# Row maxima of the fourth head pair beside the first half's exponentials, and causal masks by 64-row matmuls

## The diff under test

The maxima of the fourth pair (`LATE_MAXIMA = (3,)`) leave the steps ahead of the attended halves. They are taken in side flows that run beside `attend_first`, one head and query tile after the other through bank 3 of each lane, from plain scores by a reduction of one bank; without a mask no difference stack is built for that pair. Its split and transposed rows follow in the same side flow and are stacked before `attend_turn2`. The 128-row identity matmul that added a causal mask becomes two of 64 rows: the upper and the lower half of the mask come from the identity and the anti-identity. Several waits are merged with the instruction behind them or swapped in order, and the turns of all five engines are new.

```diff
+LATE_MAXIMA = (3,)
...
-    "max_rows": {"max_stacked1": 32, "bank3": 1},
-    "attend_first": {"multiplied": 3, "bank1": 8},
+    "attend_first": {"multiplied": 3, "bank1": 8, "bank3": 2 * NT * len(LATE_MAXIMA) + 1, "max_parts": 1, "max_stacked1": 32},
...
-        stacks = [("stack" if causal else "stack_diff", a2) for a2 in range(LANE_PAIRS)]
-        largest = [("row_max" if causal else "row_max_diff", (a2, causal)) for a2 in range(LANE_PAIRS)]
-        part = stacks[:2] + [largest[0], stacks[2], largest[1], ("max_split", (0, causal)), stacks[3], largest[2]]
-        part += [("max_rows_first", 0), largest[3], ("max_split", (1, causal)), ("max_rows", 1)]
+        stacks = [("stack" if causal or a2 in LATE_MAXIMA else "stack_diff", a2) for a2 in range(LANE_PAIRS)]
+        largest = [("row_max" if causal else "row_max_diff", (a2, causal)) for a2 in range(LANE_PAIRS) if a2 not in LATE_MAXIMA]
+        part = stacks[:2] + [largest[0], stacks[2], largest[1], ("max_split", (0, causal)), stacks[3]] + largest[2:]
+        part += [("max_rows_first", 0)]
...
+        def mask_scores(outs, upright, flipped):
+
+            for ones_at, mask in ((identb, upright), (antib, flipped)):
+                for par, to in outs:
+                    last = pe.matmul(to, ones_at[half(par), :], mask[half(par), :], start=False, stop=ones_at is antib)
+            return last
...
                 if causal:
-                    for par in range(2):
-                        last = pe.matmul(bank(s, 2 * k + par)[:, qt * P:n], identb[:, :], mask_qb[:, :], start=False, stop=True)
+                    last = mask_scores([(par, bank(s, 2 * k + par)[:, qt * P:n]) for par in range(2)], mask_qb, mask_qf)
...
+        LATE_FILLS = tuple(itertools.product(LATE_MAXIMA, QUERY_ORDER, range(2)))
+
+        def late_max_t(c, s, arg):
+            causal = arg[1]
+            for i, (a2, qt, par) in enumerate(LATE_FILLS):
+                n = (qt + 1) * P if causal else T
+                yield
+                c.wait_free(3, i)
+                last = pe.matmul(bank(s, 3)[:, 0:n], q_stack(s)[half(par), a2, qt * P:(qt + 1) * P], k_stack(s)[half(par), a2, 0:n],
+                                 start=True, stop=not causal)
+                if causal:
+                    last = mask_scores([(par, bank(s, 3)[:, qt * P:n])], mask_qb, mask_qf)
+                last.then_inc(c.fills(3), 1)
+            yield from max_rows_t(c, s, 1)
+
+        def late_max_v(c, s, arg):
+            causal = arg[1]
+            for i, (a2, qt, par) in enumerate(LATE_FILLS):
+                n = (qt + 1) * P if causal else T
+                yield
+                v.wait_ge(c.filled(3), c.fill(3, i))
+                v.tensor_reduce(minus_max(s)[:, qt, par, a2:a2 + 1], bank(s, 3)[:, 0:n], AXX, ALU.max,
+                                negate=causal).then_inc(c.drains(3), 1)
+            yield from max_split_v(c, s, (1, causal))
...
                     if causal:
-                        for par in range(2):
-                            last = pe.matmul(bank(s, par)[:, 0:P], identb[:, :], mask_kb[:, :], start=False, stop=True)
+                        last = mask_scores([(par, bank(s, par)[:, 0:P]) for par in range(2)], mask_kb, mask_kf)
...
+                if q == 0:
+                    pe.wait_ge(c.drained(3), c.fill_past(3))
...
-        SIDE = {"sync": {}, "gpsimd": {"gram": gram_p}, "tensor": {"gram": gram_t},
+        SIDE = {"sync": {}, "gpsimd": {"gram": gram_p}, "tensor": {"gram": gram_t, "attend_first": late_max_t},
...
+                "vector": {"prepare": prepare_v, "gram": gram_v, "attend_first": late_max_v, "moe0_in": lambda c, s, arg: router_v(c, s, 0, False),
```

The merged waits look like this one, where the wait for a semaphore that used to be a step of its own now follows the engine's own wait:

```diff
-            yield from c.after(v.scalar_tensor_tensor(delta, ar(s, XB, 1024), 0.0, e, ALU.max, ALU.subtract))
-            yield
-            v.wait_ge(c.sem("softplus_part"), c.nth("softplus_part", 3))
+            yield from c.after(v.scalar_tensor_tensor(delta, ar(s, XB, 1024), 0.0, e, ALU.max, ALU.subtract),
+                               c.sem("softplus_part"), c.nth("softplus_part", 3))
```

More of the change, by code:

```diff
@@ L3 @@
 from contextlib import ExitStack
+import itertools
 import numpy as np
@@ L158 @@
[L158 to L161, removed]
@@ L171 @@
-    "tensor":
[L172 to L180, removed]
+        "011010110110002120220320023310103110110023020011111321010101010010011010101010110100100011101100001011001011101022133221"
@@ new lines @@
+        "101111012131313131131312121213100020103030303100000020001321212020101000001100110100110101010111011111010101001111000010"
+        "010001101100000001100011100000011101212021202020002002102002300101000001113101301131112112111312310033203113331310031111"
+        "011010011110001111111100111011001010101010000000001101111111111000000000001000001010100011110100111010011010110101001010"
+        "101010001010101010101010101010101110000111101100101001100101101011101101100010111011110101100101000110000003223232323232"
@@ new lines @@
+        "322322233323301101100101110101000130323222332232323322333232322010100110010100000000100111111011100100000001110111011111"
+        "011010010010111001110001101101010010010011123232233232323222223333301100011010010011101100010101101010110101101101100010"
+        "110110101110110010010001100003223232323232322322323233310011100011101101000133022333322233233223322322312200101100110010"
+        "00001111101",
+    "scalar":
+        "210010001011100200122110321000030130011321300111303221131211001111100100010110000100101101100110110001111001100001100110"
+        "101231111101010001010010100100011101100011100111011100000110001021003000110001111010111011011110011110110111010000000001"
+        "101110100000100011011011001010110110011101110010100011011110000100111100100001010101012031010101010110010101010011010103"
+        "210100103100201011100111000010010010100111001000101101010110001111111000010011111011010010101010102010130101010101010110"
+        "101010101010101101010111011100101000101110101000101111000100011010101203101010101010110100101010100101031001010110012001"
+        "13121001001100111000100110101010010110100110100100111",
@@ new lines @@
+    "tensor":
+        "010100121103021223020031311032030131123232231010101110100010010000110101011100110110011001110010100011010010011101001101"
+        "010011011101100011111111101000001100100000010011010101100101100110101111110111000000001111110000010001010011000001000111"
+        "111100000000010110110111010111110110011111011001111101101110110000000000001111111001000101000100100100100011110010101100"
+        "110101101010010011001101011001101010111101010101001011011011000011001101100100030123223230231023231023101231001100101101"
+        "001101001101001100101101001010110011100010010110010010100011011010001110100110010001100001010100110101010010000111011001"
+        "100101110001111111110000010010011111110100101010010110100111010101001110010100211323232032312302132013020011013001100101"
+        "101001110010110010110001101101010100101101101010110111101100010100101011100101001010110011001003202321321320312320312031"
+        "120130011001011001011001011001011001101100001010101110100110001001010111100010010111100010110100101001010101000110110011"
+        "000011100101001110111000110011000111",
@@ L181 @@
     "gpsimd":
-        "011023101001100101110010100101011010010100110001110001011000110101101001",
+        "011023110100100011010011100101011010010100110001110001011000111001101001",
 }
@@ L300, in fill_past, with after @@
         return self.base.get(f"bank{b}", 0) - back
-    def after(self, ins):
+    def after(self, ins, sem=None, value=None):
         self.own["n"] += 1
@@ L307, in after @@
         yield
+        if sem is not None:
+            self.eng.wait_ge(sem, value)
         self.eng.wait_ge(self.own["sem"], end)
@@ L349, in network @@
         mask_qb = sb("mask_qb", [P, P], BF16)
+        antib = sb("antib", [P, P], BF16)
+        mask_kf = sb("mask_kf", [P, P], BF16)
+        mask_qf = sb("mask_qf", [P, P], BF16)
         sel8b = sb("sel8b", [3 * E, E], BF16)
@@ L597, in mamba_in_s @@
             yield
+            a.wait_ge(c.filled(0), c.fill(0))
             a.wait_ge(setup["weights_loaded"], 16)
-            a.wait_ge(c.filled(0), c.fill(0))
             a.activation(xl(s), bank(s, 0)[:, :], ACT.Identity, bias=w("ln_b", s, 1), scale=w("ln_w", s, 1)).then_inc(c.drains(0), 1)
@@ L618, in mamba_dir_t @@
             last.then_inc(c.fills(0), 1)
-            yield
-            pe.wait_ge(c.drained(0), c.fill(0, 1))
             for h in range(2):
@@ L623, in mamba_dir_t @@
                 c.wait_free(2 + h, 1)
+                pe.wait_ge(c.drained(0), c.fill(0, 1))
                 pe.matmul(bank(s, 2 + h)[:, :], w("W_dt", s * DI + h * P, P)[0:RK, :],
@@ L695, in mamba_dir_v @@
             yield
+            v.wait_ge(c.drained(1), c.fill(1))
             v.wait_ge(setup["halved"], 2)
[L697 to L701, removed]
```

(78 more changed lines are left out.)

43 lines of the change are left out of this document (9 added, 34 removed).

## The program it belongs to

```python
# inside _L1_ffn_ref, called twice (no mask)
scores = jnp.einsum('bhqd,bhkd->bhqk', q, k) / jnp.sqrt(jnp.float32(HD))
attn_w = jax.nn.softmax(scores, axis=-1)
ctx = jnp.einsum('bhqk,bhkd->bhqd', attn_w, v)
# inside _L1_attn_b_ref, called once between the two
causal = jnp.triu(jnp.ones((s, s), dtype=bool), k=1)
scores = jnp.where(causal[None, None], -jnp.inf, scores)
attn = jax.nn.softmax(scores, axis=-1)
out = jnp.einsum('bhqk,bhkd->bhqd', attn, v)
```

## Baseline

| | us |
|---|---|
| median of 3 runs | 770.78 |
| lowest to highest | 765.96 to 774.33 |
| profiled execution, span of the slowest core | 765.1 |
| spans of all cores in it | 754.2 to 765.1 |
| PE busy | 631.5 (83%) |
| VectorE (DVE) busy | 447.0 (58%) |
| ScalarE (ACT) busy | 428.1 (56%) |

### Its profile

The page is one execution under the profiler, slowest core; times in us unless marked ns, Lnnn a source line. Parts: engine busy times, 40 slices in busy tenths (PEclk is TensorE's granted clock), DMA queues, the critical chain, the costliest instruction groups (busy, mean ns, idle before and its releaser), DMA issues.

```text
span 765.1 us, 12115 instructions; the slowest of 8 cores (754.2 to 765.1 us)
## 1 busy us (share of the span) xinstructions
PE 631.5 (83%) x4162; PEld 420.4 (55%) x4162; DVE 447.0 (58%) x1480; ACT 428.1 (56%) x845; POOL 108.6 (14%) x98
## 2 busy tenths in 40 slices
PE   3795887888798889795876879997889887788996
PEld 1455777764486458573641138984532364115996
DVE  2852977867768787887695033137880379204314
ACT  1778999921363146341478946542136457895542
POOL 1200888844001000100000000000000000000000
PEclk9765778888699999997896999999977999699998
DMA  9910252400000000100000000000000000000000
GB/s 278 321 66 33 59 110 72 121 28 1 0 1 1 1 0 2 29 2 1 1 1 3 1 1 1 1 1 27 2 3 2 1 1 2 3 1 0 1 1 16
DMA packets 8372, 22.93 MB, mean 30 GB/s; under 512 B 936, under 2 KB 3384, under 8 KB 7928
## 3 DMA queue, kind: packets, MB, share of 16 engines
q1 hardware_dynamic: 6888, 10.11, 5.4%
q10 hardware_dynamic: 1424, 12.04, 4.9%
HBM read 21.60 MB, written 0.39 MB: 29 GB/s over the span
## 4 chain that ended last, share of the span: by engine, by line
PE 53%; DVE 18%; ACT 17%; issue 5%; POOL 3%; DMA 3%; ACTq 0%; DVEq 0%; SPq 0%; POOLq 0%
PE bank L2104 7%; PE bank L2091 7%; PE bank L1492 5%; ACT arena L1990 5%; PE bank L1941 4%; ACT arena L804 4%; PE bank L1224 4%; DVE arena L1853 4%; ACT arena L810 3%; PE bank L1234 3%; POOL arena L829 3%; PE bank L1917 2%; PE bank L495 2%; DVE arena L1198 2%; DMA arena<-rows_dram 1%
## 5 line engine op out<-in xcount | busy, mean ns | idle before, releaser
L456 POOL TENSOR_TENSOR small<-small,mhalf 128x2 f32<-128x2 f32 x30 | 21.1, 706 | 579.6 <-DVE small L443 579.6
L1990 ACT ACTIVATE arena<-bank 128x1024 f32<-128x1024 f32 (+3 forms) x96 | 82.3, 919 | 14.7 <-PE bank L1921 8.8
L829 POOL TENSOR_TENSOR arena<-arena 128x1024 f32<-128x1024 f32 x32 | 74.7, 2366 | 53.1 <-DVE arena L822 44.7
L2120 ACT ACTIVATE arena<-bank,weights 128x256 f32<-128x256 f32 x128 | 54.1, 473 | 48.8 <-PE bank L2091 48.6
L822 DVE TENSOR_TENSOR_SCAN arena<-arena,bank 128x1024 f32<-128x1024 f32 x32 | 71.0, 2271 | 16.2 <-PE bank L769 16.2
L2104 PEld LDWEIGHTS bank<-weights,arena 128*128 128x128 f32 x512 | 65.2, 191 | 3.7 <-issue 0.8
L2104 PE MATMUL bank<-weights,arena 128*128 128x128 f32 x512 | 65.9, 274 | 0.6 <-DVE arena L2134 0.6
L2091 PE MATMUL bank<-arena,weights 128*128 128x256 f32 x256 | 65.4, 382 | 1.2 <-ACT arena L2120 1.1
L1492 PE MATMUL bank<-arena,weights 128*128 128x256 bf16 (+1 forms) x480 | 55.5, 266 | 10.4 <-issue 5.5
L1965 DVE RECIPROCAL arena<-bank 128x16 f32<-128x16 f32 x12 | 3.1, 258 | 103.6 <-PE bank L1950 103.6
L2134 DVE SCALAR_TENSOR_TENSOR arena<-bank,arena 128x128 f32<-128x128 f32 x64 | 19.4, 346 | 71.1 <-PE bank L2104 70.9
(11 more groups left out here) (323 smaller groups left out, 1163.7 us busy)
## 6 DMA issues: line engine op xcount, KB each, us to landing
arena<-rows_dram SPq DMA_DIRECT2D x32, 256.0 KB, 4.2
weights<-in_wts ACTq DMA_DIRECT2D x1, 6612.0 KB, 33.6
consts<-in_consts ACTq DMA_DIRECT2D x1, 1256.5 KB, 15.3
weights<-in_wts ACTq DMA_DIRECT2D x1, 1032.0 KB, 12.5
arena<-in_tables SPq DMA_DIRECT2D x8, 128.0 KB, 2.2
weights<-in_wts ACTq DMA_DIRECT2D x1, 960.0 KB, 10.0
rows<-in_rows ACTq DMA_DIRECT2D x1, 896.0 KB, 35.4
weights<-in_wts ACTq DMA_DIRECT2D x1, 609.0 KB, 7.6
```

What stands on the lines that cost most here:

```text
L829: g.tensor_tensor(BX(s, n), BX(s, n), CB(s, n).unsqueeze(1).to_broadcast([P, 2, T]), ALU.mult).then_inc(c.raises("state_c"), 1)
L1990: a.activation(quad_probs(s, kt, two, n), both_banks(s, 0, n), ACT.Exp, scale=SCORE_SCALE).then_inc(c.drains(1), 1)
L2120: a.activation(h1(s, e, j), lane_bank(s, j % 2), ACT.Gelu, bias=w("be1", e * 4 + j, 1)).then_inc(c.drains(j % 2), 1)
```

## Expected

VectorE's row maxima were taken to bound the stretch ahead of the attended half, with PE nearly as busy in the causal attention, then ScalarE's exponentials; -20 + 9 + 2 = -9 us gave 761.5 us, between 748 and 774 us.

## On the chip

Faster: a run takes 1.3% less time than it did.

The changed kernel takes 758.86 us (median of four executions, 755.92 to 762.44), the kernel before 772.56 us in the same comparison (median of four, 765.96 to 820.94). The ratio is 0.9872, with a 95% interval from 0.9822 to 0.9921: about 1.3% faster; the forecast was 761.5 us. The profiled execution has a span of 754.0 us on its slowest core. On those the median core takes 750.8 us after (30 cores). The cores of the kernel before are on record only for the executions taken beside the experiments, where the median core takes 761.2 us (43 cores), so a difference from 750.8 us is one between two comparisons.

A forecast was written before the change was run, and what follows sets the result against it.

The forecast's parts named there:

- the one that the prediction put first: Ahead of the attended halves: taking the fourth pair's row maxima out of that stretch brings 20 us off the path.
- Masks and merged waits: 2 us lost: Causal masks and waits: split masks double 128 matmuls of 0.24 us, half the rows each; with merged waits, 2 us lost.
- 20 us come off ahead of the exponentials: Ahead of the attended halves: VectorE's row maxima shrink by about 7.5 us per non-causal attention, 5 in the causal one.
- 9 us are given back beside the exponentials: First halves' exponentials: the moved work costs about 3 us in each of three attentions, as PE lacks slack.
- PE's missing room: First halves: 7.2 us of extra score matmuls against 4.4 us slack; causal, 5 us of scores and masks against 2.4.
- The way to the other side: First halves: one-bank fills hold PE while ScalarE starves; 27 us given back, about 780 us; chance 0.14 slower by over 1%.

## Afterwards

### Why the prediction was right, and where it was not

The time and the direction were right: 761.5 us forecast, 758.86 measured, ratio 0.9872 (0.9822 to 0.9921). The sum reached it through terms that erred in opposite ways, so that it came out so close is partly luck.

**The main cause** is not the one that the prediction put first. The gain hangs on the 64-row causal masks. With them turned back into one 128-row matmul, and nothing else, the changed kernel took 772.11 us, a ratio of 0.9997 (0.9931 to 1.0064) to the kernel before: the gain was gone, and the causal attention went from 79.5 to 88.4 us. A 128-row weight load between 64-row matmuls stood idle 0.17 us until those had run; a 64-row load starts beside them. This saves 0.11 us in each of the 32 steps between scores and exponentials, 3.5 us. It saves more where late score matmuls with masks of their own stand in between: with 128-row masks the first causal half took 17.5 us without late maxima and 21.2 us with them, with 64-row masks 14.7 and 14.9 us. Put into the kernel before by themselves, the 64-row masks shortened the causal attention by 2.3 us and the median core by some 3 us (758.2 against 761.2, from four cores).

The second cause is the merged waits and the new order of turns, with some 4 us: with only these, the median core took 757.5 us against 761.2 before, from six cores and so a rough figure. Between two kernels that both have 64-row masks and no late maxima, old waits and order against new ones, it was 758.2 against 751.0 us, 7 us. In which stage these us lie was not shown, nor which of the merged or swapped waits brings them.

**"Masks and merged waits: 2 us lost."** This is the step that failed, in sign and size. The prediction counted instructions: 128 mask matmuls doubled, of half the rows each. It should have counted changes between 64-row and 128-row work on PE's path to the exponentials. Turning the masks back cost 8.0 us on the median core (750.8 to 758.8), and the waits and the order, held to be a loss too, were a gain.

**"20 us come off ahead of the exponentials."** Too much by 7 to 10 us. The first maskless attention reached its first exponential 5.9 us sooner (45.9 to 40.0, forecast 7.5), the second 1.8 us (42.5 to 40.7, forecast 7.5), the causal one 2.6 to 5.0 us (47.6 with 64-row masks and no late maxima, 45.0 with them, 42.6 with them in this attention alone; forecast 5). Part of the causal figure is the granted clock: two cores of the changed kernel also took 42.4 us. That is 10 to 13 us. In the second maskless attention 5 of the 16 late reductions ran ahead of the first exponential, and in the causal one 7, so only part of the work moved.

**"9 us are given back beside the exponentials."** The total was right, the split and the cause less so: the forecast had 3 us in each attention, from PE's missing room. The halves grew by 6.9 us in the first maskless attention (16.9 and 16.7 to 23.3 and 17.2), by 2.1 us in the second (17.7 and 17.2 to 19.6 and 17.4) and by 0.2 us in the causal one (14.7 and 12.7 to 14.9 and 12.7, both with 64-row masks). The prediction held VectorE to have room, with 10.9 us of reductions in a 20 us stretch; but nearly all of them stood together in its first 12 us, two banks for sixteen reductions of 0.687 us, and PE, in order, stood behind them. With reductions cut to a quarter of the columns, 0.290 us each, 2.5 of the 6.4 us of the longer first half went. The rest stayed, with PE's extra matmuls at 0.61 us each the likely holder, since the clock there was 0.50 throughout; this was not tested by itself.

Off and back on leave nothing: with all late maxima undone the median core took 751.0 us, with them 750.8. With them in the causal attention alone it took 748.0 us, so there they were worth about 3 us, what the clock gave in that attention included. By the profiles, the 2.8 us between 748.0 and 750.8 stand for the most part not in the maskless attentions, which were 0.1 and 1.1 us longer with late maxima, but in the causal one behind them: 79.5 us against 76.7, with 19.8 us at half clock against 10.2. Why the clock fell for longer there was not found.

**The way to the other side**, PE held by the single bank while ScalarE starves, is real but was priced too high: ScalarE waited 4.9 us for PE in the 12 us concerned, in one attention, where the prediction had 9 us in each of three.

### What to carry to other kernels

Look on PE's path for a matmul that uses all rows between matmuls that use half of them, however short it is. The sign here was idle time before its weight load that nothing in the profile ended, 0.17 us a time, and half-row pieces paid although they doubled the instructions. When work is moved beside a stretch that "has room", read the room where the work will stand, not over the whole stretch: here VectorE's reductions filled 10.10 of the first 12.00 us, and through PE, which runs in order, ScalarE waited 4.9 us. And undo each part of a bundled change alone, and together with others: here the headline part was worth nothing in sum, the masks were worth some 3 us alone and 8 us beside the late maxima, and it was the smallest lines of the diff that carried the time.

### What the runs showed of the hardware

- At full clock a 128-row weight load began 0.26 us after a pair of 64-row matmuls of 384 columns had begun; a 64-row load for the same rows of the mask began after 0.01 us.
- After scores of 512 columns the idle time before the 128-row load was 0.23 us at full clock and 0.44 us at half clock (the second line is the kernel with 128-row masks, the first the one with the merged waits and the new order alone):

```profile
583.73 0.11 PEld L1796 LDWEIGHTS bank<-mask_kb,identb 128*128 128x128 bf16 x2 [0.23 <-issue]
570.83 0.13 PEld L1790 LDWEIGHTS bank<-mask_kb,identb 128*128 128x128 bf16 x2 [0.44 <-issue]
```

- What two 64-row mask matmuls save over one of 128 rows was all the same 0.11 us at either clock: scores of 512 columns with their masks took 0.61 and 0.50 us at full clock, 0.93 and 0.83 us at half clock.
- The granted clock differed with what the kernel had PE do: in the first half of the first maskless attention the median core stood at half clock for 9.5 us before, for 15.5 us after and for 12.1 us with the short reductions; in the causal first half for 10.0 us before, 4.5 us after and 12.9 us with 128-row masks.
- It also differed between the cores of one execution, all with the same instructions: in the changed kernel's causal attention two cores had 10.2 us at half clock and took 76.6 us, five had about 20 us and took 79.5 or 79.6 us.
